# Rows of two attention blocks finished in one piece, and one row-maximum operation over both score banks of a block

## The chip, the cores and the metric

One core of a Trainium2 chip. The metric is device time in microseconds of one execution of the whole program, inputs in the chip's memory to output in it.

## The reference

`x` has 8 sequences of 512 tokens of 128 features. Each token is normalised, then goes two ways: a windowed attention with 16 heads of 8 features, in which a token sees itself and the 63 tokens before it, and a mixture of 16 experts (best 4 of 2 groups of 4) with a shared expert. The output is `x + s * g`.

```python
xn = _layernorm(x, axis=-1)
s = _L0_attn_ref(xn, Wq, Wk, Wv, Wo)      # scores / sqrt(8), softmax over the window, times v, times Wo
g = _silu(_L0_ffn_ref(xn, ...))           # gate, top 4 experts, silu(g) * u, down, plus shared expert
x = x + s * g
```

All weights are eight times as large as they were drawn first, so the softmax needs its maxima taken off.

## The kernel before

It is written engine by engine, each engine's instructions in a fixed order, with semaphores between engines and hardware loops over sequences. There are two stages. The first, up to about 238 us of the profile, computes the experts of all sequences, chunk by chunk, and writes queries, keys and values in three bf16 parts to scratch memory. The second is the attention, and the change lies in it alone.

The attention goes over the 8 sequences, each in 8 steps of one block of 64 queries (`BLOCKS`). A step number k runs from 0 to 7 in a sequence; j counts blocks over all sequences. A block has 16 heads in two halves of 8 (`HALVES`), and each half's scores fill one PSUM bank of 128 keys by 512 (8 heads by 64 queries). Four banks hold the scores of two blocks. The stages of a block are spread over steps by lags: the value products of a block run 3 steps after its scores (`PV_LAG`), the transposes of its rows 4 steps after (`O_LAG`), the output of a tile of two blocks from step 6 on (`OUT_LAG`).

In a step each engine does the following, in this order:

- PE (`step` at L1330): mask and scores of block j into two banks (L1265, L1267); the value products of block j - 3, 16 of them, eight for each half (L1299, L1300), into one of two PSUM banks `ps_pv`, by the block's parity; the shift of block j - 1, 32 small products that take the row maxima off the scores in PSUM (L1281); in even steps the output projection of a tile (L1310), in odd steps the transpose back to tokens (L1314); the transpose of the finished rows of block j - 4 (L1305) into the bank its values came from; the transpose of block j's maxima (L1274).
- DVE (`step` at L1056): the row maxima of block j, one operation for each half (L1010), in 32x32 transposed blocks; for block j - 3 the reciprocals of the softmax sums (L1029) and the sum of the three value parts (L1033); the negated maximum over four pieces (L1017), which waits for PE's transpose; the normalised rows (L1040); the gating (L1048, even steps) or the residual (L1053, odd steps); the low part of the negated maximum (L1022), for which PE's shift waits.
- ACT (`probabilities` at L710): the exponentials of both halves, each after its half's shift (L715); the copy of transposed rows to `o_t`, two pieces of 64x64 (`o_copy`, L732); the casts of both halves to 16 bits (L722).
- POOL (`half_block`, L561): for each half, what the cast left over. PE's value products wait for it half by half.
- SP issues the loads of the next sequence's queries, keys and values and the stores, after counts of scores, values and outputs.

A row maximum waits for the scores of its half (`score_ok`) and for the transpose of the maxima two blocks ago. PE's values wait for the row copy of the block before last, since transposed rows lie in the bank that the values will fill:

```python
wait(pe, otc_ok, m - 1)
```

PE, DVE and ACT run sequence 0 straight and sequences 1 to 7 in a loop, so that step 7 of each of these is followed by a loop's end.

## Time and profile before

| what | value |
|---|---|
| median of 3 runs | 431.96 us (429.64 to 432.21) |
| the profiled execution | 430.95 us, its span 429.2 us |
| granted clock of TensorE, mean | 0.988 |
| PE busy | 397.1 us, 93% of the span |
| weight loads busy | 318.4 us, 74% |
| DVE busy | 330.3 us, 77% |
| ACT busy | 299.4 us, 70% |
| POOL busy | 303.2 us, 71% |

The span runs from the first to the last instruction of the program; the execution's own time is a little longer. Busy shares are of the whole span, in which the expert stage and the attention stage have different loads; the attention stage is the last 190 us or so. PE stands for matmuls, PEld for the weight loads that overlap them; matmuls are pipelined, so that one's end lies behind the next one's start. Line numbers (L1010) are those of the listing above; "bank" is any PSUM bank, "work" the tile that holds the 16-bit parts of the probabilities and the rows.

### The profile page before, as it was taken

What the parts mean: (1) busy time and instruction counts of PE and PEld (TensorE: products, weight loads), DVE (VectorE), ACT (ScalarE), POOL (GpSimd) and SP (SyncE); (2) the same over time, 40 slices, a digit from 0 to 9 for tenths busy, and PEclk for the clock granted to TensorE, in tenths of its full rate; (3) what the DMA queues carried; (4) which work ended last, traced back from release to release, by engine and by line L of the source; (5) the groups of instructions that cost most, each with busy time, mean ns of one, the idle gap of its engine ahead of it and who ended that gap; (6) DMA issues with size and microseconds to landing.
All of it is one profiled execution on the core that took longest, in us unless ns stands there. A gap on an engine that the chain in (4) does not pass through costs nothing.

```text
span 429.2 us, 15367 instructions
## 1 busy us (share of the span) xinstructions
PE 397.1 (93%) x5438; PEld 318.4 (74%) x5503; DVE 330.3 (77%) x857; ACT 299.4 (70%) x626; POOL 303.2 (71%) x282
## 2 busy tenths in 40 slices
PE   5888999999979999999989898889999999999996
PEld 5566677777757787777757687778888888888873
DVE  6597666569895655655545698889999999999993
ACT  3633565655536667687645689779998989898993
POOL 5506988755647977677746688678888888888883
PEclk9899999999998999999989999999999999999999
DMA  9950222200001565637985256648484939383600
GB/s 205 213 83 0 73 66 84 59 23 2 0 1 47 148 190 157 192 111 222 206 264 171 63 124 123 106 108 158 99 162 94 165 83 173 85 174 79 133 12 20
DMA packets 57312, 48.08 MB, mean 112 GB/s; under 512 B 14400, under 2 KB 53696, under 8 KB 55744
## 3 DMA queue, kind: packets, MB, share of 16 engines
q1 hardware_dynamic: 57280, 47.68, 47.8%
q8 instruction: 17, 0.28, 0.3%
q14 instruction: 15, 0.12, 0.1%
HBM read 24.85 MB, written 22.81 MB: 111 GB/s over the span
## 4 chain that ended last, share of the span: by engine, by line
PE 76%; DVE 7%; issue 5%; POOL 4%; ACT 3%; DMA 2%; SPq 1%; POOLq 0%; ACTq 0%; DVEq 0%
PE bank L1094 11%; PE bank L1281 11%; PE bank L1095 11%; PE bank L1096 11%; PE bank L1267 9%; PE bank L1265 4%; PE bank L1299 3%; PE bank L1300 3%; PE bank L1201 3%; PE bank L1310 2%; PE bank L1274 2%; PE bank L1113 2%; DMA q_scr<-qk_part 1%; POOL h_lo L525 1%; PE bank L1305 1%
## 5 line engine op out<-in xcount | busy, mean ns | idle before, releaser
L525 POOL TENSOR_TENSOR h_lo<-hid,h_hi 128x512 fp32r<-128x512 f32 x72 | 93.4, 1299 | 72.7 <-ACT h_hi L678 53.2
L1010 DVE TRANSPOSE_TENSOR_REDUCE mx<-bank 128x16 f32<-128x512 f32 x128 | 84.1, 695 | 4.6 <-PE bank L1267 2.3
L561 POOL TENSOR_TENSOR work<-sil,work 128x512 f16<-128x512 f32 x64 | 72.9, 1161 | 18.5 <-ACT work L722 9.4
L561 POOL TENSOR_TENSOR work<-hid,work 128x512 f16<-128x512 f32 x64 | 72.9, 1161 | 17.9 <-ACT work L722 12.0
L966 DVE TENSOR_TENSOR sil<-sil,bank 128x512 f32<-128x512 f32 x64 | 43.9, 685 | 47.0 <-PE bank L1096 41.7
L673 ACT ACTIVATE sil<-bank 128x512 f32<-128x512 f32 x72 | 43.0, 598 | 47.7 <-PE bank L1096 47.1
L1281 PE MATMUL bank<-nm_f,head_row 128*128 128x32 bf16 x2048 | 60.9, 176 | 0.0
L1281 PEld LDWEIGHTS bank<-nm_f,head_row 128*128 128x128 bf16 x2048 | 55.9, 96 | 0.5
L678 ACT CAST h_hi<-hid 128x512 fp32r<-128x512 f32 x72 | 44.2, 613 | 9.7 <-DVE hid L969 8.2
L969 DVE TENSOR_TENSOR hid<-sil,bank 128x512 f32<-128x512 f32 x64 | 43.9, 686 | 4.0 <-PE bank L1201 1.8
L715 ACT ACTIVATE hid<-bank 128x512 f32<-128x512 f32 x64 | 34.7, 595 | 9.6 <-PE bank L1281 7.7
L715 ACT ACTIVATE sil<-bank 128x512 f32<-128x512 f32 x64 | 34.7, 594 | 7.9 <-PE bank L1281 6.9
L1299 PE MATMUL bank<-v_win,work 128*128 128x50 bf16 x512 | 36.4, 185 | 2.9 <-issue 1.1
L1094 PE MATMUL bank<-h_hi,dn_hi 128*128 128x512 f32 x72 | 36.2, 503 | 1.0 <-POOL h_lo L525 1.0
L722 ACT CAST work<-hid 128x512 f16<-128x512 f32 x64 | 36.4, 616 | 0.7
L722 ACT CAST work<-sil 128x512 f16<-128x512 f32 x64 | 36.4, 617 | 0.7
L1300 PE MATMUL bank<-v_win,work 128*128 128x50 bf16 x512 | 36.0, 183 | 0.0
L1299 PEld LDWEIGHTS bank<-v_win,work 128*128 128x128 f16 x512 | 30.0, 96 | 4.6 <-ACT work L732 2.3
L1033 DVE TENSOR_REDUCE o_sum<-bank 128x128 f32<-128x384 f32 x64 | 31.7, 495 | 0.0
L1267 PE MATMUL bank<-q_stack,k_stack 128*128 128x64 bf16 x512 | 25.4, 193 | 5.6 <-ACT sil L715 3.8
L1300 PEld LDWEIGHTS bank<-v_win,work 128*128 128x128 f16 x512 | 30.1, 96 | 0.0
L1267 PEld LDWEIGHTS bank<-q_stack,shared 128*128 128x128 bf16 x512 | 23.5, 98 | 7.6
(219 smaller groups left out, 1022.9 us busy)
## 6 DMA issues: line engine op xcount, KB each, us to landing
v_win<-v_scr SPq DMA_DIRECT2D x16, 400.0 KB, 3.2
q_stack<-q_scr SPq DMA_DIRECT2D x16, 384.0 KB, 7.5
k_stack<-k_scr SPq DMA_DIRECT2D x8, 480.0 KB, 5.9
shared<-k_scr SPq DMA_DIRECT2D x8, 480.0 KB, 5.6
v_scr<-v_tok SPq DMA_DIRECT2D x8, 400.0 KB, 2.5
q_scr<-qk_part SPq DMA_DIRECT2D x16, 192.0 KB, 2.4
x_all<-in_L_attn_x SPq DMA_DIRECT2D x8, 256.0 KB, 3.5
q_scr<-qk_part SPq DMA_DIRECT2D x16, 128.0 KB, 2.3
```

The source lines that it names most:

```text
L525: nc.gpsimd.tensor_tensor(h_lo[h][:, :], hid[h][:, :], h_hi[h][:, :].bitcast(f32), ALU.subtract).then_inc(hlo_ok, 1)
L561: nc.gpsimd.tensor_tensor(p_lo[k], prob[k][:, :], p_hi[k], ALU.subtract).then_inc(plo_ok, 1)
L715: nc.scalar.activation(prob[at][:, :], ps_s[at][:, :], ACT.Exp).then_inc(prob_ok, 1)
L722: nc.scalar.copy(p_hi[at], prob[at][:, :]).then_inc(phi_ok, 1)
L1010: nc.vector.tensor_reduce(mx[k % 2][:, h * 2 * POS:(h + 1) * 2 * POS], ps_s[(k * HALVES + h) % SBANKS][:, :].rearrange("p (n q) -> p n q", ...
L1094: mm(dst, a_hi, b_hi, start=start, stop=False)
L1095: mm(dst, a_hi, b_lo, start=False, stop=False)
L1096: return mm(dst, a_lo, b_hi, start=False, stop=stop)
L1267: last = mm(dst[:, pos * BLK:(pos + 1) * BLK], k_stack[u][:, head, at:at + 2 * BLK], q_stack[u][:, head, at:at + BLK], start=False, stop=T ...
L1281: last = mm(ps_s[(k * HALVES + h) % SBANKS][:, cols], head_row[:, h * 2 * POS + row, :], nm[k % 2], start=False, stop=True, skip_group_che ...
L1299: mm(dst, p_hi[at][:, cols], v, start=True, stop=False)
L1300: last = mm(dst, p_lo[at][:, cols], v, start=False, stop=True)
```

## The change

The row maximum of a block becomes one operation over the 1024 columns of both its banks, which are allocated as one PSUM tensor; it waits for the scores of both halves. The finishing of rows goes by pairs of blocks: one reciprocal and one normalisation for two blocks in the second block's step, the two transposes one behind the other in the next (odd) step, both into the second bank, and two copies of 64x128 in place of four of 64x64. The sum of value parts stays one operation for each block. The value products write their two heads to places 200 columns apart, so that the rows come out in the order of the heads. Values of even blocks no longer wait for row copies but for the value sum and reciprocals of the earlier pair; those of odd blocks wait for the pair's row copies. `o_sum` and `o_norm` move to a free part of `work`.

```diff
--- before.py
+++ after.py
@@ -172,17 +172,22 @@
                       for at in (4 * SEQ, 6 * SEQ))
         o_t, z_t = (work[:, n * SEQ:(n + 1) * SEQ] for n in range(2))
         y_out = work[:, 2 * SEQ:3 * SEQ].rearrange("p (t d) -> p t d", d=D)
-        o_sum = sb("o_sum", [P, HEADS, HD], f32)
-        o_norm = [sb(f"o_norm{p}", [P, D], f32) for p in range(2)]
-
-        bank = [ctx.enter_context(nc.psum_tensor(f"bank{n}", [P, SEQ], f32)) for n in range(8)]
+        o_sum = work[:, 3 * SEQ:3 * SEQ + 2 * D].rearrange("p (n h d) -> p n h d", n=2, d=HD)
+        o_norm = work[:, 3 * SEQ + 2 * D:4 * SEQ].rearrange("p (n e) -> p n e", n=2)
+
+        score_banks = [ctx.enter_context(nc.psum_tensor(f"score_banks{n}", [P, 2 * SEQ], f32)) for n in range(2)]
+        bank = [score_banks[n // 2][:, n % 2 * SEQ:(n % 2 + 1) * SEQ] for n in range(4)]
+        value_banks = ctx.enter_context(nc.psum_tensor("value_banks", [P, 2 * SEQ], f32))
+        bank += [value_banks[:, n * SEQ:(n + 1) * SEQ] for n in range(2)]
+        bank += [ctx.enter_context(nc.psum_tensor(f"bank{n}", [P, SEQ], f32)) for n in (6, 7)]
 
         ps_g, ps_u, ps_c, ps_y, ps_m = bank[0:2], bank[2:4], bank[4:6], bank[6], bank[7]
 
         FIRST_BANKS, FIRST_LOGITS, FIRST_GATES = [ps_m, ps_g[0], ps_g[1], ps_u[1]], ps_c[0], ps_y
 
         ps_s, ps_pv, ps_o, ps_mx = bank[0:SBANKS], bank[4:6], bank[6], bank[7]
-        o_rec = [ps[:, HEADS * VC:HEADS * VC + HEADS] for ps in ps_pv]
+        o_rec = ps_pv[1][:, HEADS * VC:HEADS * VC + 2 * HEADS]
+        value_pair = value_banks[:, :].rearrange("p (n w) -> p n w", n=2)[:, :, 0:HEADS * VC].rearrange("p n (h c) -> p n h c", c=VC)
 
 
         x_in = [sem(f"x_in{b}") for b in range(BATCH)]
@@ -713,23 +718,22 @@
                     act.wait_ge(shift_ok, n + 1)
                     wait(act, plo_ok, n - PBUFS + 1)
                     nc.scalar.activation(prob[at][:, :], ps_s[at][:, :], ACT.Exp).then_inc(prob_ok, 1)
-                if not (first and j < O_LAG - 1):
-                    o_copy(b, j - O_LAG + 1)
+                if (j - O_LAG + 1) % 2 == 1 and not (first and j < O_LAG - 1):
+                    rows_out(b, (j - O_LAG + 1) // 2)
                 for h in range(HALVES):
                     n, at = (b * BLOCKS + j) * HALVES + h, (j * HALVES + h) % PBUFS
                     act.wait_ge(prob_ok, n + 1)
                     wait(act, pv_ok, n - PBUFS + 1)
                     nc.scalar.copy(p_hi[at], prob[at][:, :]).then_inc(phi_ok, 1)
 
-            def o_copy(b, j):
-
-                act.wait_ge(ot_ok, b * BLOCKS + j + 1)
-                if j % 2 == 0:
-                    wait(act, att_ok, (b - 1) * TILES + j // 2 + 1)
-                at = j % BLOCKS * BLK
+            def rows_out(b, t):
+
+                act.wait_ge(ot_ok, b * TILES + t + 1)
+                at = t % TILES * P
                 for h in range(2):
                     rows = slice(h * BLK, (h + 1) * BLK)
-                    last = nc.scalar.copy(o_t[rows, at:at + BLK], ps_pv[j % 2][rows, rows])
+                    last = nc.scalar.copy(o_t[rows, at:at + P].rearrange("p (n q) -> p n q", n=2),
+                                          ps_pv[1][rows, 0:2 * P].rearrange("p (n q) -> p n q", n=2)[:, :, rows])
                 last.then_inc(otc_ok, 1)
 
             def seq(b, first):
@@ -738,8 +742,8 @@
             seq(0, True)
             with act.Fori(1, BATCH) as b:
                 seq(b, False)
-            for j in range(BLOCKS - O_LAG + 1, BLOCKS):
-                o_copy(BATCH - 1, j)
+            for t in range((BLOCKS - O_LAG + 1) // 2, TILES):
+                rows_out(BATCH - 1, t)
 
 
         @block.vector
@@ -1001,14 +1005,11 @@
                     route_piece(1, k)
 
 
-            def row_max(j, k, h):
-                n = j * HALVES + h
-                dve.wait_ge(score_ok, n + 1)
-                if h == 0:
-                    wait(dve, mxt_ok, j - 1)
-
-                nc.vector.tensor_reduce(mx[k % 2][:, h * 2 * POS:(h + 1) * 2 * POS],
-                                        ps_s[(k * HALVES + h) % SBANKS][:, :].rearrange("p (n q) -> p n q", q=32),
+            def row_max(j, k):
+                dve.wait_ge(score_ok, HALVES * (j + 1))
+                wait(dve, mxt_ok, j - 1)
+
+                nc.vector.tensor_reduce(mx[k % 2][:, :], score_banks[k % 2][:, :].rearrange("p (n q) -> p n q", q=32),
                                         AX.X, ALU.max, apply_transpose=True).then_inc(mx_ok, 1)
 
             def minus_max(j, k):
@@ -1022,24 +1023,23 @@
                 nc.vector.tensor_tensor(nm[k % 2][LO_ROW:LO_ROW + HALF_ROWS, :], nm_f[k % 2][0:HALF_ROWS, :],
                                         nm[k % 2][0:HALF_ROWS, :], ALU.subtract).then_inc(nm_ok, 1)
 
-            def denominator(j, p):
-                wait(dve, onorm_ok, j)
+            def denominators(q):
+                wait(dve, onorm_ok, q)
+                dve.wait_ge(pv_ok, 2 * HALVES * (q + 1))
+                nc.vector.reciprocal(o_rec.rearrange("p (n h) -> p n h", n=2), value_pair[:, :, :, VC - 1]).then_inc(orec_ok, 1)
+
+            def value_sum(j, p, q):
                 dve.wait_ge(pv_ok, HALVES * (j + 1))
-                o = ps_pv[p][:, 0:HEADS * VC].rearrange("p (h c) -> p h c", c=VC)
-                nc.vector.reciprocal(o_rec[p], o[:, :, VC - 1]).then_inc(orec_ok, 1)
-
-            def value_sum(j, p):
-                o = ps_pv[p][:, 0:HEADS * VC].rearrange("p (h c) -> p h c", c=VC)
-                nc.vector.tensor_reduce(o_sum[:, :, :], o[:, :, 0:PARTS * HD].rearrange("p h (n d) -> p h d n", n=PARTS),
+                wait(dve, onorm_ok, q)
+                nc.vector.tensor_reduce(o_sum[:, p, :, :], value_pair[:, p, :, 0:PARTS * HD].rearrange("p h (n d) -> p h d n", n=PARTS),
                                         AX.X, ALU.add).then_inc(osum_ok, 1)
 
-            def normalise(j, p):
-                dve.wait_ge(osum_ok, j + 1)
-                dve.wait_ge(orec_ok, j + 1)
-                wait(dve, ot_ok, j - 1)
-                nc.vector.tensor_tensor(o_norm[p][:, :].rearrange("p (h a d) -> p a h d", h=2, d=HD),
-                                        o_sum[:, :, :].rearrange("p (a h) d -> p a h d", h=2),
-                                        o_rec[p].rearrange("p (a h) -> p a h", h=2).unsqueeze(3).to_broadcast([P, HEADS // 2, 2, HD]),
+            def normalise(q):
+                dve.wait_ge(osum_ok, 2 * (q + 1))
+                dve.wait_ge(orec_ok, q + 1)
+                wait(dve, ot_ok, q)
+                nc.vector.tensor_tensor(o_norm.rearrange("p n (h d) -> p (n h) d", d=HD), o_sum.rearrange("p n h d -> p (n h) d"),
+                                        o_rec.unsqueeze(2).to_broadcast([P, 2 * HEADS, HD]),
                                         ALU.mult).then_inc(onorm_ok, 1)
 
             def gated(b, t):
@@ -1059,15 +1059,16 @@
                 rows = not (first and k < PV_LAG) and not (tail and k >= PV_LAG)
                 m, p = j - PV_LAG, (k - PV_LAG) % 2
                 if not tail:
-                    for h in range(HALVES):
-                        row_max(j, k, h)
+                    row_max(j, k)
+                q = b * TILES + (k - PV_LAG) // 2
                 if rows:
-                    denominator(m, p)
-                    value_sum(m, p)
+                    if p == 1:
+                        denominators(q)
+                    value_sum(m, p, q)
                 if not tail:
                     minus_max(j, k)
-                if rows:
-                    normalise(m, p)
+                if rows and p == 1:
+                    normalise(q)
                 if not (first and k < OUT_LAG) and not (tail and k >= OUT_LAG):
                     out_b, t = b if k >= OUT_LAG else b - 1, (k - OUT_LAG) % BLOCKS // 2
                     if k % 2 == 0:
@@ -1269,7 +1270,7 @@
                     last.then_inc(score_ok, 1)
 
             def max_transpose(j, k):
-                pe.wait_ge(mx_ok, HALVES * (j + 1))
+                pe.wait_ge(mx_ok, j + 1)
                 wait(pe, nmf_ok, j)
                 nc.tensor.transpose(ps_mx[0:HALF_ROWS, 0:P], mx[k % 2][:, :], ident[:, :]).then_inc(mxt_ok, 1)
 
@@ -1282,30 +1283,36 @@
                                   start=False, stop=True, skip_group_check=True)
                     last.then_inc(shift_ok, 1)
 
-            def values(b, j, m):
+            def values(b, j, m, q):
 
                 u, p = j // UNIT_BLOCKS, j % 2
                 if j % UNIT_BLOCKS == 0:
                     pe.wait_ge(v_in[u], 16 * (b + 1))
-                wait(pe, otc_ok, m - 1)
+                if p == 0:
+                    wait(pe, osum_ok, m - 1)
+                    wait(pe, orec_ok, q)
+                else:
+                    wait(pe, otc_ok, q)
                 for h in range(HALVES):
                     at = (j * HALVES + h) % PBUFS
                     pe.wait_ge(plo_ok, m * HALVES + h + 1)
                     for pr in range(PAIRS):
                         pos = h * POS + 2 * pr
-                        dst = ps_pv[p][:, pos * VC:(pos + 2) * VC]
-                        v = v_win[u][:, j % 2, j % UNIT_BLOCKS // 2, pos * VC:(pos + 2) * VC]
+                        dst = ps_pv[p][:, 0:HEADS * VC].rearrange("p (o a c) -> p a o c", o=2, c=VC)[:, pos // 2, :, :]
+                        v = v_win[u][:, j % 2, j % UNIT_BLOCKS // 2, pos * VC:(pos + 2) * VC].rearrange("p (o c) -> p o c", o=2)
                         cols = slice(pr * P, (pr + 1) * P)
                         mm(dst, p_hi[at][:, cols], v, start=True, stop=False)
                         last = mm(dst, p_lo[at][:, cols], v, start=False, stop=True)
                     last.then_inc(pv_ok, 1)
 
-            def rows_transpose(m, p):
-                pe.wait_ge(onorm_ok, m + 1)
-                nc.tensor.transpose(ps_pv[p][:, 0:P], o_norm[p][:, :], ident[:, :]).then_inc(ot_ok, 1)
+            def rows_transpose(q):
+                pe.wait_ge(onorm_ok, q + 1)
+                for n in range(2):
+                    last = nc.tensor.transpose(ps_pv[1][:, n * P:(n + 1) * P], o_norm[:, n, :], ident[:, :])
+                last.then_inc(ot_ok, 1)
 
             def project_out(b, t):
-                pe.wait_ge(otc_ok, b * BLOCKS + 2 * t + 2)
+                pe.wait_ge(otc_ok, b * TILES + t + 1)
                 wait(pe, y_done, b * TILES + t)
                 mm(ps_o[:, 0:P], wo_t[:, :], o_t[:, t * P:(t + 1) * P], start=True, stop=True).then_inc(att_ok, 1)
 
@@ -1339,7 +1346,7 @@
                 if tail and k > 0:
                     idle_while(ps_mx, 3)
                 if has(PV_LAG):
-                    values(b if k >= PV_LAG else b - 1, (k - PV_LAG) % BLOCKS, j - PV_LAG)
+                    values(b if k >= PV_LAG else b - 1, (k - PV_LAG) % BLOCKS, j - PV_LAG, b * TILES + (k - PV_LAG) // 2)
                 if has(1):
                     shift(j - 1, k - 1)
                 if first and k == OUT_LAG:
@@ -1350,8 +1357,8 @@
                         project_out(out_b, t)
                     else:
                         tokens_back(out_b, t)
-                if has(O_LAG):
-                    rows_transpose(j - O_LAG, (k - O_LAG) % 2)
+                if (k - O_LAG) % 2 == 1 and has(O_LAG):
+                    rows_transpose(b * TILES + (k - O_LAG) // 2)
                 if not tail:
                     max_transpose(j, k)
             for k in range(BLOCKS):
```

## Rows read from the trace of the kernel before

**Rows 1.** The page, part 4: shares of the chain of waits by engine.

```profile
PE 76%; DVE 7%; issue 5%; POOL 4%; ACT 3%; DMA 2%; SPq 1%; POOLq 0%; ACTq 0%; DVEq 0%
```

**Rows 2.** Busy time in one sequence's stretch: us, PE, PEld, DVE, ACT, POOL, clock, DMA.

```profile
306.00:328.00 22.00, 20.99 (x550) 18.35 (x556) 21.29 (x66) 20.12 (x49) 18.22 (x17) 1.00 0.67 130
```

**Rows 3.** Timeline of DVE, two steps: start us, us, line, operation, count [idle].

```profile
315.91 1.31 DVE L1010 TRANSPOSE_TENSOR_REDUCE mx<-bank 128x16 f32<-128x512 f32 x2
317.15 0.23 DVE L1029 RECIPROCAL bank<-bank 128x16 f32<-128x16 f32 x1
317.29 0.49 DVE L1033 TENSOR_REDUCE o_sum<-bank 128x128 f32<-128x384 f32 x1
317.70 0.26 DVE L1017 TENSOR_REDUCE nm_f<-bank 32x32 f32<-32x128 f32 x1
317.89 0.26 DVE L1040 TENSOR_TENSOR o_norm<-o_sum,bank 128x128 f32<-128x128 f32 x1
318.09 0.27 DVE L1053 TENSOR_TENSOR work<-bank,x_all 128x128 f32<-128x128 f32 x1
318.39 0.21 DVE L1022 TENSOR_TENSOR nm_f<-nm_f 32x32 bf16<-32x32 f32 x1
318.63 1.31 DVE L1010 TRANSPOSE_TENSOR_REDUCE mx<-bank 128x16 f32<-128x512 f32 x2
...
321.35 1.31 DVE L1010 TRANSPOSE_TENSOR_REDUCE mx<-bank 128x16 f32<-128x512 f32 x2
```

**Rows 4.** Timeline of ACT, the probabilities of block 2 of a sequence.

```profile
316.79 1.09 ACT L715 ACTIVATE sil<-bank 128x512 f32<-128x512 f32 x2 [0.16 <-PE bank L1281]
317.76 0.42 ACT L732 COPY work<-bank 64x64 f32<-64x64 f32 x2
318.20 1.14 ACT L722 CAST work<-sil 128x512 f16<-128x512 f32 x2
```

**Rows 5.** Timeline of POOL, the low parts of the same block.

```profile
318.98 2.29 POOL L561 TENSOR_TENSOR work<-sil,work 128x512 f16<-128x512 f32 x2 [0.43 <-PE bank L1300]
```

**Rows 6.** Timeline of PE, steps 3 to 5 of the same sequence.

```profile
316.12 0.95 PE L1281 MATMUL bank<-nm_f,head_row 128*128 128x32 bf16 x32
...
317.28 0.28 PE L1274 MATMUL bank<-ident,mx 128*32 128x128 f32 x1
317.67 0.40 PE L1267 MATMUL bank<-q_stack,shared 128*128 128x64 bf16 x8
...
318.15 0.40 PE L1267 MATMUL bank<-q_stack,shared 128*128 128x64 bf16 x8
318.39 0.19 PE L1299 MATMUL bank<-v_win,work 128*128 128x50 bf16 x1
...
320.37 0.40 PE L1267 MATMUL bank<-q_stack,shared 128*128 128x64 bf16 x8
...
321.32 0.20 PE L1299 MATMUL bank<-v_win,work 128*128 128x50 bf16 x1
...
321.54 0.95 PE L1281 MATMUL bank<-nm_f,head_row 128*128 128x32 bf16 x32
```

**Rows 7.** Timeline of PE: scores of step 7, of the next step 0, of step 1.

```profile
325.77 0.40 PE L1267 MATMUL bank<-q_stack,shared 128*128 128x64 bf16 x8
...
328.92 0.40 PE L1267 MATMUL bank<-q_stack,k_stack 128*128 128x64 bf16 x8 [0.51 <-ACT sil L715]
...
331.55 0.40 PE L1267 MATMUL bank<-q_stack,k_stack 128*128 128x64 bf16 x8
```

**Rows 8.** Waits in 300 to 400 us: us in total, times, longest.

```profile
PEld bank L1274 <- DVE mx L1010: 3.8, 19, 0.2
```

**Rows 9.** Groups by shape, ACT: two copies out of PSUM, xcount | busy us, mean ns.

```profile
L583 ACT CAST wt_hi<-bank 128x256 fp32r<-128x256 f32 x1 | 0.4, 372 | 0.5 <-PE bank L1102 0.5
...
L586 ACT CAST wt_hi<-bank 128x128 fp32r<-128x128 f32 x1 | 0.3, 272 | 0.0
```

**Rows 10.** Groups by shape, DVE: an operation over 256 columns.

```profile
L855 DVE TENSOR_TENSOR q_stack<-q_stack 128x256 f32<-128x256 f32 x2 | 0.9, 426 | 0.1
```

## The prediction, made before the changed kernel was timed

> **What bounds the kernel now.** I read the page first. Its chain of waits lies on PE for 76% of the span [rows 1], which invites the reading that only PE's work counts. The busy times by stretch, taken over one sequence of the attention stage, correct that: of 22.00 us PE is busy 20.99, but DVE 21.29, and ACT 20.12; the granted clock is 1.00, the higher of its two levels (2.4 GHz), so it plays no part [rows 2]. Three engines are full to within 2 us, so the question is which loop closes last, and that needs the timelines.
>
> DVE: from one row maximum to the next is 2.72 us in both steps shown, and every operation starts before or about when the one ahead ends; the table names no wait [rows 3]. PE, on the other hand, waits for DVE ahead of the transpose of the maxima in 19 of 37 steps, 0.20 us each [rows 8]: those are the odd steps, where PE has less of its own to do. So DVE has no slack, PE has 0.20 in every second step.
>
> There is a second loop with no slack, and it does not go through DVE. Follow block 2: its shift starts on PE at 316.12 [rows 6]; the two exponentials at 316.79, which ACT had waited for; the two row copies at 317.76; the two casts at 318.20 [rows 4]; the two subtractions on POOL at 318.98, ending at 321.27, after POOL stood idle 0.43 [rows 5]; the ninth value product, which needs the second of them, at 321.32, and behind it on PE the shift of block 4 at 321.54 [rows 6]. The pieces are 0.67 + 0.97 + 0.44 + 0.78 + 2.29 + 0.05 + 0.22 = 5.42 us. PE does the values of block j ahead of the shift of block j + 2, so this link must fit into two steps, and two steps take just 5.42. The DVE pair (315.91 to 321.35) takes 5.44 [rows 3]. Both loops are tight today; relieving one alone gives nothing.
>
> **The change, part by part.**
>
> *Row maximum.* Two operations are busy 1.31 us and hold DVE for 1.24 until the next starts [rows 3]. For 512 more columns in one operation the rows give two slopes: from 128 to 384 columns 0.26 to 0.49 us, 0.9 ns a column [rows 3]; from 128 to 256 columns 0.26 to 0.426 us, 1.3 ns a column [rows 3, 10]. That puts the one operation 0.16 us below or 0.02 above today's pair: 1.08 to 1.26. I take the middle, 1.17, a saving of 0.07. It now needs both banks' scores. Today it starts at 318.63 and the second bank is done at 318.15 + 0.40 = 318.55 [rows 3, 6], so this wait is free until DVE is 0.08 us earlier in a step.
>
> *Reciprocals, normalising, value sums.* Per pair one reciprocal instead of two: 0.14 + 0.02 for 16 more columns, saving 0.12. One normalisation over 256 columns: 0.20 plus 0.11 to 0.16 by the same two slopes, 0.33 for 0.40. The value sums stay, two of 0.41. So an even step holds DVE 1.17 + 0.16 + 0.41 + 0.19 + 0.33 + 0.30 + 0.24 = 2.80 us, an odd one 1.17 + 0.41 + 0.19 + 0.30 + 0.24 = 2.31: 5.11 a pair for 5.44. But the saving falls in the odd step, while the heavy even one lies in a loop with PE: scores until both banks stand 0.88 [rows 6], 0.05 to be seen, 2.80 of DVE, the odd row maximum to its end 1.25, and 0.45 from that end (317.22) to the next scores at 317.67 [rows 3, 6]: 5.43. So DVE gains idle time, and its loop stays where it is.
>
> *Row copies on ACT.* Four copies of 64x64 a pair become two of 64x128, and all of them now stand in even blocks, between the exponentials and the casts. From 256 to 128 columns a copy out of PSUM falls from 372 to 272 ns [rows 9], 0.78 ns a column, so 64 columns more are 0.05 us each: 0.44 becomes 0.54. Ends: 0.44 if the columns are hidden, 0.56 if each takes the whole 272 ns of the 128-partition copy. The link of an odd block falls to 5.42 - 0.44 = 4.98. **The link of an even block grows to 5.52**, and a pair of steps holds one of each, so the pair cannot be shorter than 5.52. This is the term that decides: ACT's total falls by 0.34 a pair, yet the piece is longer where it is waited for.
>
> What a row shows here is that ACT is not full: it had been idle 0.16 us for PE ahead of the exponentials [rows 4]. The Trainium skill (Perfetto Trace Analysis, Optimizing Scalar/DVE Operations) says that an engine which isn't saturated but makes others wait is better served by smaller instructions; by it the joined copies are the wrong way for ACT, and the sum would be the 5.52 above rather than the 5.08 that ACT's total alone suggests (5.42 less 0.34).
>
> *PE.* The transposes of a pair's rows both move to the odd step; per pair the work is equal, and what moves goes to where PE waited. The value products write two pieces of 25 columns instead of 50 together; no row shows such a target, so 0, with the upper end a tenth of the 0.22 of a half block. New waits: even blocks' values wait for value sum and reciprocals of the pair before, two steps old, covered by a whole step. Odd blocks' values wait for the row copies, which would end at 317.76 + 0.54 = 318.30 where the values' turn comes at 318.39 [rows 4, 6]: covered by about 0.1, and what is queued behind, the shift, has a short link in that parity. SP's and POOL's waits count scores, values and outputs as before; no transfer moves.
>
> *Where a sequence ends.* From step 7 to the next step 1 PE takes 331.55 - 325.77 = 5.78, with a gap of 0.51 at the loop's end [rows 7]. That exceeds 5.52, so here PE sets the time and the 0.20 wait of step 7 can go in part: -0.10. *The end of the kernel:* the last rows need about 0.3 more (normalisation 0.13, a transpose 0.1, copies 0.1), while the last block's casts no longer stand behind copies (0.44): taken as 0.
>
> **The sum.** Per sequence three pairs at +0.10 and one seam at -0.10: +0.20. Seven of the eight sequences run so; the first, which is still filling, I cost at 0. That is +1.4 us. The profiled execution took 430.95 us (span 429.2), 1.0 below the median of the three runs, 431.96, and within their spread. +1.4 gives 432.3 on the one and 433.4 on the other; I take **432.9**. With the ends: copies at 0.44 give 7 x -0.10, 430.3 on the profiled time; a row maximum of 1.26 brings the DVE loop to 5.43 + 0.18 = 5.61, some +4.7, 436.7 on the median.
>
> **Rivals.** *Faster: DVE alone is the pace* (chance 0.11). For it: DVE's steps show no wait, and PE waits for DVE. The pair would fall from 5.42 to what PE needs: an unhindered even step takes 2.63 [rows 7], an odd one 2.71 less the wait of 0.20, so 5.14; three pairs at -0.28 and a seam at -0.20 are -1.04 a sequence, 7 x that -7.3: about 424.5 in full, 428 if half of it comes. Against: the block link of 5.42 would have to have slack, and POOL's end is followed by the value product within 0.05. The Trainium skill, on the same page and in the same section, holds that grouping into larger operations raises throughput where the engine is saturated; DVE's row of 21.29 of 22.00 fits that condition, and by the rule this rival would be the outcome.
>
> *Slower: the joined row maximum takes DVE's loop past 5.52* (chance 0.17). Its place is the even step, where scores of both banks, the longer step of DVE and the next row maximum stand in series. From 1.22 us on it decides, since two of them lie in the loop. At 1.31, the busy time of today's pair, the loop is 5.71: three pairs at +0.29 and the seam at +0.20 make 7.5 us, 439. For it: half of the first operation overlaps with the second bank's scores today, and that ends. Against: a whole operation's start-up should be saved.
>
> *Nothing moves* (chance 0.12): the copies cost what they did and both loops stay at 5.42; only the seam gains, 430.5 to 431.5.
>
> **How the numbers follow.** The forecast has 0.60. A measurement of this kernel can tell about 1% from no change, 427.6 to 436.3 here. Faster than that: the first rival where it comes in full, 0.10, and 0.02 from the third: 0.12. Slower: most of the second, 0.14, and 0.04 from the upper end of the forecast: 0.18. The rest, 0.70, lies between. The range, 428.5 to 438.5, leaves out the full first rival and the upper half of the second.
>
> **What the profile after would show.** The even blocks' link from shift to shift at about 5.5 with the two copies at 0.54, POOL's idle uneven from block to block, PE waiting at the ninth value product of even blocks and hardly at the maxima; DVE with waits of 0.2 to 0.3 a pair ahead of the row maximum or of its second reduction; a row maximum near 1.24 long. I am wrong if odd steps shorten to 2.5 without even ones growing, if PE's wait moves to the row maximum instead, or if the 25-column targets slow the value products.

## The result, and the profile after

The changed kernel takes **439.56 us** (median of 6, 435.95 to 444.26), the kernel before beside it 431.15 (429.2 to 432.64). The ratio is 1.016, 95% interval 1.012 to 1.020: slower. The ratio leaves out the two longest runs of the changed kernel as slow ones, and the profiled one (443.65, span 441.9) is one of those. By the ratio the changed kernel takes about 438.0 us, just inside the forecast's range of 428.5 to 438.5; the median of all six lies 1.1 above it. The loss is 6.9 us by the ratio and 8.4 by the medians, where the forecast had added up 1.4. The changed kernel's executions fall into two groups, 435.95 to 437.98 and 441.13 to 444.26, of which more below.

First the part that was forecast. Timeline of DVE in the changed kernel, steps 2 and 3 of a sequence (start us, us, line, operation, count, and idle time before it with its releaser):

```profile
343.78 1.25 DVE L1012 TRANSPOSE_TENSOR_REDUCE mx<-score_banks 128x32 f32<-128x1024 f32 x1
344.95 0.33 DVE L1029 RECIPROCAL value_banks<-value_banks 128x32 f32<-128x32 f32 x1
345.20 0.49 DVE L1034 TENSOR_REDUCE work<-value_banks 128x128 f32<-128x384 f32 x1
345.61 0.27 DVE L1018 TENSOR_REDUCE nm_f<-bank 32x32 f32<-32x128 f32 x1
345.80 0.40 DVE L1041 TENSOR_TENSOR work<-work,value_banks 128x256 f32<-128x256 f32 x1
346.13 0.27 DVE L1048 TENSOR_TENSOR work<-bank,g_t 128x128 f32<-128x128 f32 x1
346.43 0.19 DVE L1023 TENSOR_TENSOR nm_f<-nm_f 32x32 bf16<-32x32 f32 x1
346.65 1.25 DVE L1012 TRANSPOSE_TENSOR_REDUCE mx<-score_banks 128x32 f32<-128x1024 f32 x1
...
349.28 1.25 DVE L1012 TRANSPOSE_TENSOR_REDUCE mx<-score_banks 128x32 f32<-128x1024 f32 x1 [0.19 <-PE score_banks L1268]
```

Beside [rows 3]: the joined row maximum holds DVE for 1.17 (343.78 to 344.95) where the pair held it 1.24, the normalisation for 0.33. The pair of steps takes 5.50 instead of 5.44, and DVE now idles 0.19 in it, so its own work is 5.31, where the forecast had 5.11. The joined reciprocal holds DVE for 0.25, not 0.16.

Timelines of ACT, POOL and PE, the link of block 2, as in [rows 4 to 6]:

```profile
347.48 1.09 ACT L720 ACTIVATE sil<-score_banks 128x512 f32<-128x512 f32 x2 [0.68 <-PE score_banks L1282]
348.45 0.52 ACT L735 COPY work<-value_banks 64x128 f32<-64x128 f32 x2
349.00 1.14 ACT L727 CAST work<-sil 128x512 f16<-128x512 f32 x2
...
349.77 2.28 POOL L566 TENSOR_TENSOR work<-sil,work 128x512 f16<-128x512 f32 x2 [1.00 <-PE value_banks L1305]
...
346.81 0.95 PE L1282 MATMUL score_banks<-nm_f,head_row 128*128 128x32 bf16 x32
...
352.11 0.20 PE L1304 MATMUL value_banks<-v_win,work 128*128 128x50 bf16 x1
...
352.32 0.95 PE L1282 MATMUL score_banks<-nm_f,head_row 128*128 128x32 bf16 x32
```

From shift (346.81) to shift (352.32) are 5.51 us, with copies of 0.52 (0.55 until the casts): the forecast's 5.52. This is the small part of the loss. What it missed stands at the head of each sequence. The changed kernel's waits between 300 and 400 us (total us, times, longest), answering [rows 8]:

```profile
POOL work L566 <- PE value_banks L1305: 18.8, 15, 2.0
...
DVE mx L1012 <- PE score_banks L1268: 4.2, 13, 0.6
...
PE score_banks L1282 <- DVE nm_f L1023: 3.4, 4, 0.8
...
PEld bank L1275 <- DVE mx L1012: 0.7, 4, 0.2
```

PE's wait at the maxima went (3.8 to 0.7, as forecast); in its place the shift, L1282, waits for the low part of the maximum, L1023: 4 times, once a sequence, 0.8 us each, a wait that the table of before does not have. Timelines of DVE, POOL and PE in step 0 of the sequence whose scores begin at 336.51, and the start of step 1:

```profile
337.48 1.25 DVE L1012 TRANSPOSE_TENSOR_REDUCE mx<-score_banks 128x32 f32<-128x1024 f32 x1 [0.59 <-PE score_banks L1268]
...
340.13 1.09 DVE L1023 TENSOR_TENSOR nm_f<-nm_f 32x32 bf16<-32x32 f32 x1
341.25 1.25 DVE L1012 TRANSPOSE_TENSOR_REDUCE mx<-score_banks 128x32 f32<-128x1024 f32 x1
...
340.02 2.27 POOL L566 TENSOR_TENSOR work<-hid,work 128x512 f16<-128x512 f32 x2 [0.18 <-ACT work L727]
...
341.28 0.97 PE L1282 MATMUL score_banks<-nm_f,head_row 128*128 128x32 bf16 x32 [0.84 <-DVE nm_f L1023]
```

The same 32x32 subtraction takes 1.09 us here and 0.19 in step 2 above. POOL's first subtraction of the two began 0.11 us ahead of it; at 1.16 us for one (mean 1161 ns on the page) it ends at 341.18, and the low part at 341.22. PE stood 0.84 for it.

Steps are given from here on as the time from one block's scores to the next, read from PE's timeline. In a settled sequence (the third and those after it, counted from sequence 2) steps 0 to 7 took 2.64, 2.68, 2.74, 2.71, 2.70, 2.71, 2.69, 3.14 before, 22.01 in all; after, 2.64, **3.75**, 2.66, 2.80, 2.71, 2.80, 2.71, 3.18 to 3.22: 23.26. Six such sequences are 7.5 us. The first sequence went from 21.36 to 26.71, +5.35, the second from 25.79 to 25.69. Together 12.75, which is the difference of the two spans (441.94 - 429.16 = 12.78). The 7.5 of the settled sequences alone is about the loss of the runs that the ratio counts. For the first sequence, the chain of waits of the changed kernel (start us, us, what):

```profile
252.28 0.32 PE score_banks L1282 x13
252.59 2.63 issue
255.22 0.69 PE score_banks L1282 x19
```

and its stretches (us, PE, PEld, DVE, ACT, POOL busy, granted clock, DMA share, GB/s):

```profile
249.00:252.00 3.00, 2.85 (x88) 2.47 (x85) 2.63 (x7) 2.47 (x6) 2.42 (x3) 1.00 1.04 156
252.00:255.00 3.00, 0.59 (x24) 0.49 (x20) 1.67 (x2) 0.22 (x1) 2.12 (x2) 0.92 0.15 22
255.00:258.00 3.00, 2.78 (x38) 2.11 (x39) 0.47 (x2) 2.45 (x6) 0.19 (x1) 0.50 0.03 5
258.00:262.00 4.00, 4.00 (x84) 3.48 (x82) 3.06 (x7) 2.28 (x5) 2.85 (x3) 0.59 0.37 104
```

In the middle of 32 shift products, after the 13th, PE does nothing for 2.63 us, and no semaphore explains it ("issue"). Behind it the granted clock is 0.50, the lower level of 1.2 GHz, so that what follows runs at half speed too. The kernel before has neither there. In its second sequence it too has a stop, of 2.34 us ahead of a transpose (266.90 to 269.25), as every kernel of this document has near that place (1.3 to 3.2 us), which makes the second sequence long in all of them.

So three questions: what the two parts of the change cost alone, why the low part is slow, and why PE stops.

### The profile page after: what moved, and what is told of

It is laid out like the page before. It is cut to its first block, busy times and chain, and to the rows that moved or that the text cites. A ratio compares the mean times of both kernels' runs of the same rounds, so it can differ in the third digit from the quotient of the medians.

```text
span 441.9 us, 15182 instructions
## 1 busy us (share of the span) xinstructions
PE 408.6 (92%) x5503; PEld 322.5 (73%) x5503; DVE 332.9 (75%) x729; ACT 289.8 (66%) x562; POOL 302.2 (68%) x282
## 4 chain that ended last, share of the span: by engine, by line
PE 72%; DVE 11%; issue 6%; POOL 4%; ACT 2%; DMA 2%; SPq 1%; DVEq 1%; POOLq 1%; ACTq 0%
PE score_banks L1282 10%; PE score_banks L1266 7%; PE score_banks L1268 6%; PE score_banks L1095 6%; PE score_banks L1097 6%; PE score_banks L1096 6%; PE bank L1095 5%; PE bank L1096 5%; PE bank L1097 5%; PE value_banks L1304 3%; PE value_banks L1202 3%; DVE nm_f L1023 2%; PE value_banks L1305 2%; PE value_banks L1114 2%; PE bank L1275 2%
## 5 line engine op out<-in xcount | busy, mean ns | idle before, releaser
L566 POOL TENSOR_TENSOR work<-sil,work 128x512 f16<-128x512 f32 x64 | 73.0, 1161 | 46.1 <-PE value_banks L1305 32.7
L1012 DVE TRANSPOSE_TENSOR_REDUCE mx<-score_banks 128x32 f32<-128x1024 f32 x64 | 80.0, 1250 | 13.8 <-PE score_banks L1268 12.3
L970 DVE TENSOR_TENSOR sil<-sil,score_banks 128x512 f32<-128x512 f32 x64 | 43.9, 686 | 46.9 <-PE score_banks L1097 41.6
L678 ACT ACTIVATE sil<-score_banks 128x512 f32<-128x512 f32 x72 | 43.0, 598 | 47.6 <-PE score_banks L1097 47.1
L1282 PE MATMUL score_banks<-nm_f,head_row 128*128 128x32 bf16 x2048 | 61.3, 176 | 9.3 <-DVE nm_f L1023 6.6
L1282 PEld LDWEIGHTS score_banks<-nm_f,head_row 128*128 128x128 bf16 x2048 | 56.1, 96 | 10.9 <-DVE nm_f L1023 7.7
L720 ACT ACTIVATE sil<-score_banks 128x512 f32<-128x512 f32 x64 | 34.7, 595 | 33.7 <-PE score_banks L1282 33.7
L973 DVE TENSOR_TENSOR hid<-sil,value_banks 128x512 f32<-128x512 f32 x64 | 44.0, 687 | 4.0 <-PE value_banks L1202 1.8
L1266 PE MATMUL score_banks<-ident_q,mask_t 128*128 128x512 bf16 x112 | 44.1, 394 | 0.2
L1304 PE MATMUL value_banks<-v_win,work 128*128 128x50 bf16 x512 | 38.2, 188 | 2.1 <-POOL work L566 1.0
L720 ACT ACTIVATE hid<-score_banks 128x512 f32<-128x512 f32 x64 | 34.7, 594 | 6.7 <-PE score_banks L1282 5.6
L1305 PE MATMUL value_banks<-v_win,work 128*128 128x50 bf16 x512 | 37.8, 186 | 0.0
L1304 PEld LDWEIGHTS value_banks<-v_win,work 128*128 128x128 f16 x512 | 30.3, 96 | 4.5 <-ACT work L735 1.5
L1305 PEld LDWEIGHTS value_banks<-v_win,work 128*128 128x128 f16 x512 | 30.5, 96 | 0.1
```

The source lines that it names most:

```text
L566: nc.gpsimd.tensor_tensor(p_lo[k], prob[k][:, :], p_hi[k], ALU.subtract).then_inc(plo_ok, 1)
L720: nc.scalar.activation(prob[at][:, :], ps_s[at][:, :], ACT.Exp).then_inc(prob_ok, 1)
L1012: nc.vector.tensor_reduce(mx[k % 2][:, :], score_banks[k % 2][:, :].rearrange("p (n q) -> p n q", q=32), AX.X, ALU.max, apply_transpose=Tr ...
L1266: mm(dst[:, :], mask[:, :], ident_q[:, :, :].rearrange("r h q -> r (h q)"), start=True, stop=True)
L1282: last = mm(ps_s[(k * HALVES + h) % SBANKS][:, cols], head_row[:, h * 2 * POS + row, :], nm[k % 2], start=False, stop=True, skip_group_che ...
L1304: mm(dst, p_hi[at][:, cols], v, start=True, stop=False)
```

## The experiments: which part costs what

**e2, the rows alone** (two row maxima a block, the rest as changed):

```diff
-                nc.vector.tensor_reduce(mx[k % 2][:, :], score_banks[k % 2][:, :].rearrange(...),
+                for h in range(HALVES): nc.vector.tensor_reduce(mx[k % 2][:, h * 2 * POS:(h + 1) * 2 * POS], ps_s[...]...
```

> Rows by pairs as in the changed kernel, but two row maxima a block as before. Theory A: DVE is 0.07 us a step later than in the changed kernel, so the meeting of low part and POOL subtraction may fall elsewhere; if one of 0.9 us or more is still in each sequence 437 to 439, if it is gone 431 to 434 with pairs at 5.5. Theory B: 435 to 438 whatever the low part's duration. Theory C: 430 to 432.

Measured: 433.31 us (median of 10), 1.0059 [1.0032, 1.0086]. A settled sequence takes 22.28, pairs of steps 5.51, the first sequence 21.29, with no stop of PE in it.

**e3, the row maximum alone** (the kernel before with score banks in pairs and one row maximum):

> The kernel before with the joined row maximum alone. Theory A: the link from shift to shift stays 5.42 and DVE is a little lighter, so 430 to 432 unless a low part meets a POOL subtraction early, which its durations would show (each of 0.9 us more a sequence gives 6 to 7 us). Theory B: 430 to 432. Theory C: 436 to 438, the row maximum starting late behind the second bank.

Measured: 436.77 us (433.27 to 437.9, 4 runs), 1.012 [1.0064, 1.0176]; pairs 5.41, a settled sequence 21.95, the low part at 0.19 to 0.25. The time is theory C's, but not for its reason: all of the loss is at the start, where the first sequence takes 26.48 and the second 27.2. Here is the stop in its chain of waits:

```profile
253.26 0.29 PE score_banks L1279 x12
253.55 2.94 issue
256.49 0.72 PE score_banks L1279 x20
```

In the settled sequences neither part alone makes the 1.09 us low part; both together do. The longer link (5.41 against 5.51) belongs to the rows, the stop to the row maximum.

**e7, one copy of two** (e2 with the low part of e1, below, and only the first of the two row copies; the rows of half the heads stay uncopied):

> Rows by pairs with two row maxima and the low part with one SBUF input, of the two row copies on ACT only the first (the rows of half the heads aren't copied). Theory A (the link of an even block through exponentials, copies, casts and POOL sets the pair of steps): the link falls by 0.26 from 5.51, and a pair of steps to 5.25, or to DVE's own 5.25 to 5.4 where that ends later; a sequence 21.5 to 21.9 us, 428 to 430. If the copies do not lie in the path, the pair stays at 5.5 and the time at 432 to 433.

Measured: 429.84 us (10 runs), 0.9967 [0.9941, 0.9993]; pairs 5.35. Half the copies gone takes 0.16 off the pair, which then no longer follows this link: 5.51 less the 0.26 of one copy would be 5.25. DVE's operations now follow one another with no wait, so the pair is theirs. Until then the copies set the pace of the settled part.

**v1, rows copied by DVE** (as e2, the copies moved from ACT to DVE, and no low part of the maximum: the shift subtracts the rounded maximum alone):

> Rows by pairs, two row maxima; the two row copies move from ACT to DVE behind the negated maximum of the odd step, and the low part of the maximum is left out (the shift takes off the high part, which softmax allows). By theory A both links fall to about 5.0, DVE has 5.25 less 0.45 plus 0.45 a pair, PE needs 5.14: a pair of 5.2 to 5.3, a sequence of 21.1 to 21.5, 424 to 428. If DVE's copies come late for the value products of the next step, a pair stays at 5.4 or more, 430 to 433.

Measured: 431.06 us (10 runs), 1.0014 [0.9982, 1.0047]; a settled sequence 21.98, pairs 5.49. That is better than e2 and no better than the kernel before: the copies take 0.58 on DVE too, and PE's values of odd blocks now start behind them there (333.53, with the copies' end at 333.40 and 0.36 behind the second scores, where the other step has 0.23).

## The experiments: the low part and POOL

**e1, one input in SBUF.** The low part as an operation of one input, written to a tile of its own, so that the shift takes the rounded maximum off alone:

```diff
-                nc.vector.tensor_tensor(nm[...][LO_ROW:...], nm_f[k % 2][0:HALF_ROWS, :], nm[k % 2][0:HALF_ROWS, :], ALU.subtract)
+                nc.vector.tensor_reduce(nm_side[LO_ROW:...], nm_f[k % 2][0:HALF_ROWS, :].unsqueeze(2), AX.X, ALU.max)
```

> The changed kernel, but the low part of the negated maximum (L1023, two SBUF inputs, 1.09 us long in step 0 of every sequence in the changed kernel's trace and 0.19 elsewhere) becomes an operation of the same shape with one SBUF input, written to a side tile; the shift then takes off the high part alone. Theory A (that operation stands still while a POOL subtraction that began just before it runs, and costs the changed kernel about 1.0 us in each of 7 sequences): all of them at 0.2 us, step 1 back from 3.75 to about 2.7, pairs of steps still 5.5, time about 7 us under the changed kernel's, 430 to 432. Theory B (the longer link through ACT and POOL is the whole loss): step 1 and the time stay, 436 to 438. Theory C (the joined row maximum behind both banks): the same, 436 to 438.

Measured: 436.76 us (433.82 to 439.46, 4 runs), 1.0124 [1.0052, 1.0197]. Timelines of POOL and DVE in e1, the same place in a sequence:

```profile
339.35 2.27 POOL L567 TENSOR_TENSOR work<-hid,work 128x512 f16<-128x512 f32 x2 [0.22 <-ACT work L728]
...
339.47 0.18 DVE L1024 TENSOR_REDUCE nm_side<-nm_f 32x32 bf16<-32x32 f32 x1
```

It starts 0.12 us behind POOL as before, and takes 0.18. Step 1 falls from 3.75 to 2.84, a settled sequence from 23.26 to 22.37: 0.9 each. The median stays above the 430 to 432 of theory A, since the stop of PE remains (first sequence 26.84); between the two profiled runs, which both have it, the time falls by 4.26 (443.65 to 439.39). The edit changes three things at once, the second input, the operation and the tile that is written, and no run here separates them.

**e4, the same in the kernel before:**

> The kernel before with the low part as an operation with one SBUF input (the shift takes off the high part alone). Theory A: there the low part falls on the end of a POOL subtraction and is 0.19 to 0.21 long, so next to nothing to win: 430 to 432. Theories B and C say nothing of it: 431.

Measured: 431.01 us (10 runs), 0.9994 [0.9974, 1.0015]. In the kernel before a settled sequence has no low part longer than 0.25, so there was next to nothing to win.

Why only with both parts? Timelines of DVE and POOL at this place, in e2 (scores of the step at 329.67) and in e3 (scores at 336.18):

```profile
333.03 0.19 DVE L1026 TENSOR_TENSOR nm_f<-nm_f 32x32 bf16<-32x32 f32 x1
...
333.17 2.27 POOL L566 TENSOR_TENSOR work<-hid,work 128x512 f16<-128x512 f32 x2 [0.24 <-ACT work L727]
```

```profile
339.68 0.19 DVE L1021 TENSOR_TENSOR nm_f<-nm_f 32x32 bf16<-32x32 f32 x1
...
340.13 2.28 POOL L563 TENSOR_TENSOR work<-hid,work 128x512 f16<-128x512 f32 x2 [0.76 <-PE bank L1298]
```

Counted from the scores of step 0, in us:

| kernel | low part starts | POOL starts | low part takes |
|---|---|---|---|
| before | 3.37 | 3.95 | 0.19 |
| rows alone (e2) | 3.36 | 3.50 | 0.19 |
| row maximum alone (e3) | 3.50 | 3.95 | 0.19 |
| both (after) | 3.62 | 3.51 | 1.09 |
| both, one input (e1) | 3.62 | 3.51 | 0.18 |

The rows take the copies out of odd blocks, so ACT's casts and POOL come 0.44 earlier. The row maximum waits for both banks, so DVE's work comes 0.13 later, with both parts 0.25. Each moves within the gap of 0.58; together they cross, and the low part starts while POOL reads.

How long it is held can be read in the kernel before as well, in its first sequence, which is still filling. Timelines of DVE and POOL there:

```profile
253.72 0.68 DVE L1022 TENSOR_TENSOR nm_f<-nm_f 32x32 bf16<-32x32 f32 x1
...
252.07 2.28 POOL L561 TENSOR_TENSOR work<-hid,work 128x512 f16<-128x512 f32 x2 [0.78 <-PE bank L1300]
```

POOL's second subtraction has 0.63 us left (to 254.35), and the low part takes 0.68. At 270.26 it takes 0.44 with 0.40 left; in e2, at 262.65, 0.96 with 0.91 left, and in three steps of each settled sequence 0.30 to 0.32 with 0.25 to 0.27 left. Each ends some 0.05 behind the subtraction that was running. With one input, at the first of these places in e4 (253.60), POOL has 0.62 left and the operation takes 0.18.

**e11, the low part ahead of the gating** in step 0 (the changed kernel with the later key load of e8, below):

```diff
+                if k == 0 and not tail:
+                    max_low(j, k)
                 if not (first and k < OUT_LAG) ...: gated or residual
...
-                if not tail:
+                if not tail and k > 0:
                     max_low(j, k)
```

> The changed kernel with the later load of keys (as e9) and one exchange on DVE: in step 0 of each sequence the low part of the negated maximum goes ahead of the gating instead of behind it, two inputs in SBUF as before. Theory (the low part is held because it starts 0.11 us behind POOL's subtraction, 3.62 against 3.51 us from the scores of the step; with rows alone it starts at 3.36, 0.14 ahead of POOL's 3.50, with the row maximum alone at 3.50 against 3.95, and neither is held): it starts 0.30 earlier, at 3.32, takes about 0.19 instead of 1.09, the shift of step 1 stands at 3.77 instead of 4.77, and a sequence takes 22.2 to 22.4 us instead of 23.26; the median falls from e9's 438.9 to 432.5 to 434. Rival (the low part is slow for where its inputs lie or for what ran ahead of it on DVE, not for POOL's start): it stays near 1.09, the sequence at 23.0 or more, 437 to 440. Second rival (the gating, now behind the low part, is what is late): 0.19 for the low part, but step 2 or 3 grows, 435 to 436.

Measured: 438.64 us (5 runs), 1.0189 [1.0161, 1.0217], where e9, the same without the exchange, has 438.89. In step 0 the theory held (start at 3.42, 0.19 us, shift of step 1 at 3.77), but its time was missed, and none of the three expectations was met as a whole: the time and the sequence are those of the first rival, the longer step 3 is that of the second, and the reason is neither's. The meeting moved two steps on. Timelines of DVE, POOL and PE in step 2 of e11:

```profile
340.53 1.17 DVE L1024 TENSOR_TENSOR nm_f<-nm_f 32x32 bf16<-32x32 f32 x1
...
340.50 2.27 POOL L567 TENSOR_TENSOR work<-hid,work 128x512 f16<-128x512 f32 x2
...
341.75 0.96 PE L1285 MATMUL score_banks<-nm_f,head_row 128*128 128x32 bf16 x32 [0.80 <-DVE nm_f L1024]
```

POOL starts 0.03 ahead, the low part takes 1.17, step 3 takes 3.74, and a sequence 23.20. So the hold goes with POOL's start, not with a step; shifting one instruction only chooses where they meet, the operation with one SBUF input ends it. That is also how the page "SBUF — State Buffer" of the Trainium skill tells it: a VectorE instruction with two SBUF inputs contends with a GpSimd instruction that reads SBUF, one with at most one such input does not, outside the two-port modes (section "Who interferes with whom"), and whichever starts first has the shared ports for the whole instruction (section "SBUF: two separate sides"). The trace agrees where POOL was first: 1.09 and 1.17 us with two inputs, each ending within 0.05 of the end of POOL's subtraction, 0.18 with one.

## The experiments: the stop of PE

**e5, two row maxima in the first sequence only** (e1 otherwise):

```diff
-                    row_max(j, k)
+                    row_max(j, k, split=first)
```

> The kernel with one SBUF input in the low part (e1), with two row maxima a block in sequence 0 alone. Theory D (the joined row maximum starts the first block 0.4 us later, PE then asks for its next piece of program while the load of 480 KB of keys runs, gets it 3 us late and stands in the shift of step 5 of sequence 0; its clock then falls for 6.8 us): sequence 0 back from 26.8 to about 21.4 us, no gap near 253 us, the later sequences 22.4 as in e1, 432 to 434 without runs at 439. Theory E (the piece of program comes late for another reason, its place in memory for one): sequence 0 stays at 26 to 27 us, 434 to 439 as in e1.

Measured: 433.6 us (431.69 to 435.06, 10 runs), 1.0061 [1.0037, 1.0085]. The first sequence takes 21.17, with no stop. So the joined row maximum in the first sequence brings it about.

**e6, the kernel before, whose very first row maximum waits for both banks:**

```diff
-                dve.wait_ge(score_ok, n + 1)
+                dve.wait_ge(score_ok, HALVES if isinstance(j, int) and j == 0 else n + 1)
```

> The kernel before, in which the very first row maximum alone waits for the scores of both banks. Theory D: step 0 of sequence 0 takes 2.5 for 2.14 us, and the gap of about 3 us in the shift of step 5 of sequence 0 appears with nothing joined, 433 to 437. Theory E: 431 to 432, as no other instruction changes.

Measured: 433.68 us, 1.0079 [1.004, 1.0119], with single runs from 430.31 to 437.24 (9 runs). The profiled run is the 430.31; it has no stop there (first sequence 21.80), against the expectation. Six of the nine lie above the longest of 30 runs of the kernel before beside them (433.33), so one wait, which makes one step 0.45 us longer, is enough to spread the times; whether the longer runs had the stop cannot be seen.

One thing that comes without a semaphore in the trace is the program itself: there are transfers of 16 KB on a queue of kind "instruction", though the trace does not say which engine's they are. DMA by queue (packets, MB, share of 16 engines) in the 5 us from the first scores on, with an issue (KB, us to landing), first in the kernel before, then in the changed one:

```profile
q1 hardware_dynamic: 37, 0.38, 29.2%
q8 instruction: 1, 0.02, 1.3%
```

```profile
q1 hardware_dynamic: 36, 0.37, 32.7%
...
shared<-k_scr SPq DMA_DIRECT2D x1, 480.0 KB, 5.0
```

The changed kernel has no instruction transfer in it. The kernel before has one, 3.7 us behind the first scores, 0.1 ahead of the first packets of the 480 KB key load. In the changed kernel and in e3 it comes 6.9 us behind them, when the packets of that load are all but through, and the next at 14.8 and 15.1 us, near the end of those of the following loads; in the kernel before that next one comes at 10.4. The stop of PE starts at 15.0 in both. In e6's profile, which has no stop, the two come at 6.4 and 10.3: the first late, the second not. So it is the second piece that goes with the stop, and over all profiled runs its time orders the stops, which begin at 15.0 in the first sequence of every kernel that has one (in us; e8 to e10 follow below, e11 stands above):

| kernel | second piece, behind the first scores | stop of PE |
|---|---|---|
| before, e2, e6, e7, v1 | 9.8 to 10.6 | none |
| e5, e4 | 11.2, 11.7 | none |
| e9 | 12.3 | 0.41 |
| e11 | 12.7 | 0.68 |
| e8, e10 | 13.0, 13.0 | 0.98, 1.23 |
| after | 14.8 | 2.63 |
| e3 | 15.1 | 2.94 |
| e1 | 15.5 | 3.30 |

Every stop ends 2.8 to 3.3 us behind the start of that transfer.

**e8, the row maximum alone with a later key load.** One wait more on SP, so that the key load of the first sequence's second half is issued some 2 us later:

```diff
                 sp.wait_ge(zero_ok, 3)
+                sp.wait_ge(mx_ok, 2)
                 sp.dma_start(k_stack[1][0:ROWS, :, :], unit_of(k_scr, 0, 1)).then_inc(stack_in[1], 16)
```

> The kernel before with the joined row maximum (as in e3) and one wait more: SP issues the load of the second half of sequence 0's keys after the second row maximum, some 2 us later than before; it is needed some 6 us after that. Theory (a 16 KB piece of PE's program, which in the kernels with a late first row maximum came 6.4 to 6.9 us behind the first scores instead of 3.7, stands behind this load's packets, and the piece after it behind the next load's): the piece comes again ahead of the load, near 4 us behind the first scores; no stall of PE near 15 us behind them; sequence 0 takes 21.5 to 21.8 us instead of 26.5; the median falls from 436.8 to 430 to 432, and the runs lie within 4 us. Rival (the stall comes from the late first row maximum itself, by some other path, or from where PE's program happens to lie): stall and 26.5 us stay, median 435.5 to 438. Second rival (the later load is itself waited for): step 4 of sequence 0 grows by 1 us or more, median 432 to 434 with no stall.

Measured: **431.39 us** (429.57 to 432.33, 12 runs), 1.0022 [1.0002, 1.0042]. DMA by queue in e8, again the first 5 us:

```profile
q8 instruction: 1, 0.02, 1.2%
...
shared<-k_scr SPq DMA_DIRECT2D x1, 480.0 KB, 5.2
```

The piece is back ahead of the load (4.2 us behind the first scores). A stop is left in the chain of waits,

```profile
252.18 0.29 PE score_banks L1280 x12
252.47 0.98 issue
253.44 0.67 PE score_banks L1280 x20
```

of 0.98 us instead of 2.94, after the same 12th product, and the granted clock is 1.00 from 252 to 262. The first sequence takes 22.64, not quite the 21.5 to 21.8 expected, since the next piece still comes at 13.0 us. With e3 at 433.27 to 437.9 the runs do not overlap: moving one load that no instruction yet waited for takes back 5.4 us between the medians. The two were measured on different chips; against the kernel before beside each it is 1.012 and 1.0022, some 4.2 us.

**e9, the changed kernel with the later load:**

> The changed kernel with the same later load of keys alone. Theory: sequence 0 falls from 26.7 to about 21.7 us, with no stall; the low part's 1.09 us in step 0 of each later sequence and their 23.26 us stay; 436 to 439 in every run, where the changed kernel has runs of 436 to 438 and of 441 to 444. Rival (the stall is not the load's doing): runs up to 444 remain, and sequence 0 stays at 26.7 in the profile.

Measured: 438.89 us (437.99 to 441.38, 5 runs), 1.0212 [1.0179, 1.0246]. In its profile the first sequence takes 22.19 instead of 26.71, and the settled ones 23.25 to 23.28 as before. The median hardly moved: the expectation that no run stays over 439 was missed by two. The profiled one (441.38) is the longest, with a stop of 0.41 us only; its first scores came at 240.17 us of the span, 2.6 later than in the changed kernel's profile (237.59), a difference of the expert stage. So what the long stop costs is read from the profiles. That it is what separates the two groups of the changed kernel's runs is likely from its size, but not shown: of the runs without a profile none can tell whether it had one.

**e10, both repairs** (e1 and the later load):

> The changed kernel with both repairs, the low part from one input in SBUF (as in e1) and the later load of keys. Theory that the loss has these two causes and the longer row copies, and no fourth: sequence 0 at 21.7 us, the later ones at 22.37, so the steady part alone, 6 x 0.36 = 2.2 us over the kernel before: 432.5 to 434, with no run over 436. If a cause is missing: 435 or more. If the joined row maximum gains anything in sequences 1 to 7: under the 433.3 of the rows alone (e2) by over 1 us.

Measured: 434.46 us (433.11 to 435.44, 6 runs), 1.0097 [1.0068, 1.0126], 4.4 less than e9 and about where e2 and e5 are, 0.5 above the 432.5 to 434 expected. First sequence 23.00 for an expected 21.7, with 1.23 us of the stop left, settled ones 22.38. This is the change with its two accidents nearly taken out: still slower than before, and the joined row maximum gains nothing over e2.

## What held and what failed in the prediction

That the time by the ratio lies inside the range is luck. The forecast's sum was +1.4 us; the range reached to 438.5 for the sake of a longer row maximum, which did not come, and what filled it was a term that the sum did not have.

*What held.* Both loops were tight; relieving DVE alone gained nothing (e3: 21.95 a sequence for 22.01). The row maximum's 1.17, the copies at 0.52 for a forecast 0.54, and the even link at 5.51 for 5.52 are the forecast's. With the low part repaired (e1) the three pairs of a settled sequence, steps 1 to 6, take about 0.3 more than before, as forecast at 0.10 each. The rule of the Trainium skill that the prediction took from Perfetto Trace Analysis (Optimizing Scalar/DVE Operations), that an engine which is not saturated but waited for is served by smaller pieces, fits: joining the copies lengthened the pair by 0.10, and ACT's saved total bought nothing. The other rule of that section of the Trainium skill, that larger operations can raise the throughput of a saturated engine, by which the first rival would have come, does not come out here: with DVE busy for 21.29 of 22.00 us, e3's joined row maximum gained 0.06 a sequence. No rival came: the joined row maximum did not carry DVE's loop past 5.52 (it is 5.50), and that the time is near that rival's 439 is chance; DVE alone was not the pace; and the links did move.

*The 0.24 for the low part, a constant in DVE's steps,* is the term that failed, and the largest steady part of the loss. It took 1.09 once in each settled sequence: 0.89 a sequence, 5.3 us over six. I let no duration of DVE depend on what POOL does. *The odd link's fall to 4.98* was right in size (the copies' 0.44 left it, and POOL started 0.44 earlier), but I took it for slack and stopped: an earlier cast is an earlier POOL. The rows that I read of the kernel before hold no long low part, but its trace does: 0.68 us in the first sequence, behind a running subtraction. Beside it, POOL's timeline laid next to DVE's at the head of a settled sequence shows the gap of 0.58 that the two changes together would close.

*"This wait is free until DVE is 0.08 us earlier"* holds in the middle of a sequence and fails at its head. There DVE does come earlier: the row maximum of step 0 waits 0.59, and the work behind it, the low part last, comes 0.25 later. By itself this costs little: step 1 of e1 is 2.84 for 2.68, and step 2 gives back half, 2.66 for 2.74.

*"The first, which is still filling, I cost at 0"* failed. The first row maximum has nothing ahead of it to hide half of it, so step 0 took 2.52 for 2.14. That alone is 0.38; behind it a piece of program came late, and the profiled run lost 5.35. e5 and e8 show the row maximum and the key load as its two conditions. That 0.4 us can decide fits with the first piece being only 0.1 ahead of the load's packets in the kernel before, and that the packets hold the pieces up is the reading that e8 bears out. What asks for a piece, and what alone sets the time of the second, stays open: in e6 the first is late and the second is not, and in e8 the first is back and the second still comes at 13.0.

*The seam's -0.10* failed too: step 7 and the next step 0 take 5.85 in e1 for 5.78. That alone makes the settled sequence +0.36 rather than +0.20 even without the meeting; 1 us in seven sequences.

## What to carry to other kernels

Where a change moves the work of two engines against each other, lay their timelines side by side and look for instructions that come to overlap: a 0.19 us VectorE operation with two inputs in SBUF cost 1.1 when a GpSimd operation began 0.03 to 0.11 us ahead of it, and an operation with one input took 0.18 in its place. The first, still filling sequence of the old kernel is worth a look for such meetings, since its engines meet in other orders. A stop of TensorE inside a run of equal instructions, with no semaphore, sends one to the instruction transfers in the DMA view: a bulk load that nobody yet waits for can be issued 2 us later. And before joining operations, ask at which place their longer piece is waited for; the engine's total says nothing of it.

## What the runs showed of the hardware

A low part with two inputs in SBUF that started while a POOL subtraction ran ended 0.05 us behind that subtraction, where 0.2 us or more of it were left (0.44, 0.68, 0.96 and 1.09 us for 0.40, 0.63, 0.91 and 1.04 left). The granted clock stayed at 1.00 from 252 to 262 us, through e8's stop of 0.98 us, and from 262 to 290 in the kernel before, through its stop of 2.34; after the stops of 2.63 and 2.94 us it went to 0.50 (1.2 GHz), and in the changed kernel 258 to 262 us still reads 0.59. A late piece of program therefore cost more than its own length: 5.35 us in the first sequence, of which the stop is 2.63 and the longer step 0 is 0.38. And the joined transposing row maximum over 1024 columns takes 1250 ns on the mean where each of the two over 512 took 695, but the two followed one another so closely that joining them saves only 0.07.
